# Local attention: the negated row maximum as the exponential's bias, and a token stage of its own

### What is the reference?

```python
h = shift_token(x); q, k, v = split(h @ wqkv, 3)
q = l2norm(q) * qs; k = l2norm(k) * ksc
q, k = rotary_xpos(q, k)
sim = einsum('bhwid,bhwjd->bhwij', q * 8.0, k)       # windows of 64, with the window before
attn = softmax(where(mask, -max, sim)); out = einsum('bhwij,bhwjd->bhwid', attn, v)
x = x + out @ wo
```

### Which lines change?

VectorE's two subtractions go. Its maximum is written negated, and ScalarE's exponential reads the scores from PSUM with that maximum as its bias. Since a bias is one value for each row, there is one exponential of 128 columns for each head, eight in a step instead of two of 512 columns. The factor 8 moves into the rotary table of q. The scores' PSUM banks are now released by the exponentials. ScalarE's first four exponentials are put ahead of the copy and squares of q and k, the last four stay behind them. Token transposition and split become a stage HT, one step ahead of PROJ; the local attention starts a step earlier, so that the FFN starts in the same step as before. On VectorE the clamp moves ahead of the cosines.

```diff
 RING = 4
-L_OFFSET = 3
-L_AFTER_F = 4
+L_OFFSET = 2
+L_AFTER_F = 3
 PREP_X, PREP_F = 14, 6
...
     SCALE_X = float(DX) ** -0.5
-    SCALE_L = 8.0
...
-    L_PROJ, L_ROT, L_SCORE, L_WEIGH, L_OUT = range(5)
+    L_HT, L_PROJ, L_ROT, L_SCORE, L_WEIGH, L_OUT = range(6)
     F_COPY, F_SHIFT, F_STAT, F_NORM, F_UP, F_DOWN = 0, 1, 2, 3, 5, 6
...
         L_AT.append(at)
-        F_AT.append(at + NS - 1)
+        F_AT.append(at + NS)
         at = F_AT[-1] + NS + L_AFTER_F
...
         l_qkt, l_qktc = signal("l_qkt"), signal("l_qktc")
-        l_s, l_max, l_sub, l_exp, l_pt, l_ptc, l_pv, l_rsum, l_o = (
-            signal(n, HL // CH) for n in ("l_s", "l_max", "l_sub", "l_exp", "l_pt", "l_ptc", "l_pv", "l_rsum", "l_o"))
+        l_s, l_max, l_pt, l_ptc, l_pv, l_rsum, l_o = (
+            signal(n, HL // CH) for n in ("l_s", "l_max", "l_pt", "l_ptc", "l_pv", "l_rsum", "l_o"))
+        l_exp = signal("l_exp", HL)
         l_ot, l_otc, l_wo = signal("l_ot"), signal("l_otc"), signal("l_wo")
...
         def bc(ap, shape):
             return ap.to_broadcast(shape)
+
+        def ht_bank(g):
+            return LB_QK if g == 0 else LB_HT
...
                         eng.wait_ge(x_topc.sem, after(x_topc, s))
+                    if s == NS - 1:
+                        eng.wait_ge(l_htc.sem, after(l_htc, s - NS + 2))
                     eng.matmul(ps[:, BIN, 256:384], hT[:, s % HTB, 1, :], wx[:, 2, :], start=True, stop=True)\
...
                 def tokens_T():
-                    s = t - L_PROJ
+                    s = t - L_HT
                     g = layer * NS + s
...
                     if layer == 0 and s == 0:
+                        eng.wait_ge(x_q.sem, after(x_q, NS - 1))
+                    if layer == 0 and s == 1:
                         eng.wait_ge(x_topc.sem, after(x_topc, NS - 1))
                         eng.wait_ge(x_v.sem, after(x_v, NS - 2))
-                    if layer == 0 and s == 1:
+                    if layer == 0 and s == 2:
                         eng.wait_ge(x_v.sem, after(x_v, NS - 1))
-                    eng.transpose(ps[:, LB_HT, 0:128], y_all[:, s, :], ident[:, :]).then_inc(l_ht.sem, 1)
+                    eng.transpose(ps[:, ht_bank(g), 0:128], y_all[:, s, :], ident[:, :]).then_inc(l_ht.sem, 1)
...
                     eng.wait_ge(l_rot.sem, after(l_rot, g))
-                    eng.wait_ge(l_sub.sem, after(l_sub, g - 1))
+                    eng.wait_ge(l_exp.sem, after(l_exp, g - 1))
                     for i in range(2 * INNER // 128):
...
                 def prob_T(c):
...
                     g = layer * NS + s
-                    eng.wait_ge(l_exp.sem, after(l_exp, g, c + 1))
+                    eng.wait_ge(l_exp.sem, after(l_exp, g, (c + 1) * CH))
                     eng.wait_ge(l_o.sem, after(l_o, g - 1, c + 1))
...
                     prob_T(0)
-                if active(L_PROJ):
+                if active(L_HT):
                     tokens_T()
...
                         eng.wait_ge(wf_in, (layer + 1) * (16 * N_WF_IN))
-                        eng.wait_ge(l_sub.sem, after(l_sub, g + NS - 1))
+                        eng.wait_ge(l_exp.sem, after(l_exp, g + NS - 1))
                     if s == 1:
...
                 def tokens_T():
-                    s = t - L_PROJ
+                    s = t - L_HT
                     g, b = layer * NS + s, s % 2
...
                     H = D // 2
-                    eng.activation(hTl[0:H, b, :], ps[0:H, LB_HT, 0:128], ACT.Copy).then_inc(l_htc.sem, 1)
-                    eng.activation(hTl[H:D, b, 1:128], ps[H:D, LB_HT, 0:127], ACT.Copy).then_inc(l_htc.sem, 1)
+                    eng.activation(hTl[0:H, b, :], ps[0:H, ht_bank(g), 0:128], ACT.Copy).then_inc(l_htc.sem, 1)
+                    eng.activation(hTl[H:D, b, 1:128], ps[H:D, ht_bank(g), 0:127], ACT.Copy).then_inc(l_htc.sem, 1)
...
                 def high_part():
-                    s = t - L_PROJ
+                    s = t - L_HT
                     g, b = layer * NS + s, s % VB
...
                 def exps(c):
...
                     g, b = layer * NS + s, s % 2
-                    eng.wait_ge(l_sub.sem, after(l_sub, g, c + 1))
-                    p = prob[:, b, c * CH:(c + 1) * CH, :].rearrange("p a b -> p (a b)")
-                    eng.activation(p, p, ACT.Exp, scale=SCALE_L).then_inc(l_exp.sem, 1)
+                    eng.wait_ge(l_max.sem, after(l_max, g, c + 1))
+                    eng.wait_ge(l_pt.sem, after(l_pt, g - 2, c + 1))
+                    for i in range(CH):
+                        h = c * CH + i
+                        eng.activation(prob[:, b, h, :], ps[:, LB_S + c, i * 128:(i + 1) * 128], ACT.Exp,
+                                       bias=top[:, b, h:h + 1]).then_inc(l_exp.sem, 1)
...
                     qk_T()
-                if active(L_PROJ):
+                if active(L_HT):
                     tokens_T()
...
                     o_T()
+                if active(L_HT):
+                    high_part()
+                if active(L_SCORE):
+                    exps(0)
                 if active(L_PROJ):
-                    high_part()
                     raw_qk()
...
                 if active(L_SCORE):
-                    exps(0)
                     exps(1)
...
         def _(eng):
             begin(eng, x_stat, x_mv, x_ve, x_norm, x_q, x_max, x_rsum, x_o, x_res,
-                  x_stat2, x_mv2, x_ve2, y_in, l_hh, l_hr, l_ss, l_ssc, l_t1, l_add, l_rot, l_max, l_sub, l_rsum, l_o, y_attn,
+                  x_stat2, x_mv2, x_ve2, y_in, l_hh, l_hr, l_ss, l_ssc, l_t1, l_add, l_rot, l_max, l_rsum, l_o, y_attn,
                   f_stat, f_mv, f_ve, f_norm, f_hid)
...
                 def split_tokens():
-                    s = t - L_PROJ
+                    s = t - L_HT
                     g, b = layer * NS + s, s % 2
...
                     eng.tensor_reduce(top[:, b, c * CH:(c + 1) * CH],
-                                      ps[:, LB_S + c, :].rearrange("p (h k) -> p h k", k=128), AX.X, ALU.max)\
+                                      ps[:, LB_S + c, :].rearrange("p (h k) -> p h k", k=128), AX.X, ALU.max, negate=True)\
                        .then_inc(l_max.sem, 1)
-
-                def subtract(c):
-                    s = t - L_SCORE
-                    g, b = layer * NS + s, s % 2
-                    eng.wait_ge(l_max.sem, after(l_max, g, c + 1))
-                    eng.wait_ge(l_pt.sem, after(l_pt, g - 2, c + 1))
-                    eng.tensor_tensor(prob[:, b, c * CH:(c + 1) * CH, :],
-                                      ps[:, LB_S + c, :].rearrange("p (h k) -> p h k", k=128),
-                                      bc(top[:, b, c * CH:(c + 1) * CH].unsqueeze(2), [128, CH, 128]),
-                                      ALU.subtract).then_inc(l_sub.sem, 1)
...
                     squares()
+                    clamp()
                     cosines()
-                    clamp()
-                if active(L_PROJ):
+                if active(L_HT):
                     split_tokens()
...
                     maxima(1)
-                    subtract(0)
-                    subtract(1)
                 if active(L_ROT):
...
     cos, sin = np.cos(ang), np.sin(ang) * sign
-    ropel = np.stack([cos * scale, sin * scale, cos / scale, sin / scale], axis=1)
+    ropel = np.stack([8 * cos * scale, 8 * sin * scale, cos / scale, sin / scale], axis=1)
     H = DX // 2
...
     tq = np.stack([c, c, s, s, -s, -s, c, c], axis=0)
```

### What does the profiler show before the change?

The page is one execution under the profiler, slowest core; times in us unless marked ns, Lnnn a source line. Parts: engine busy times, 40 slices in busy tenths (PEclk is TensorE's granted clock), DMA queues, the critical chain, the costliest instruction groups (busy, mean ns, idle before and its releaser), DMA issues.

```text
span 1048.9 us, 32639 instructions
## 1 busy us (share of the span) xinstructions
PE 949.2 (90%) x12268; PEld 838.3 (80%) x12390; DVE 866.1 (83%) x2021; ACT 640.3 (61%) x1291; POOL 568.9 (54%) x616
## 2 busy tenths in 40 slices
PE   4899899999978999999999899789999999998998
PEld 3788788888856777777777799767777777777998
DVE  3576766677669999999999677699999999997775
ACT  2344434434437777777777566477777777775664
POOL 2444434444346766666666343367766666664553
PEclk9999999999989999999999999999999999999999
DMA  7100000000000000000000000000000000000011
GB/s 214 44 3 2 18 23 3 3 3 3 2 1 2 2 2 2 2 2 2 2 2 2 12 2 2 21 1 2 2 2 2 2 2 2 2 2 1 22 32 32
DMA packets 17754, 12.60 MB, mean 12 GB/s; under 512 B 4884, under 2 KB 16064, under 8 KB 17600
## 3 DMA queue, kind: packets, MB, share of 16 engines
q1 hardware_dynamic: 17600, 10.50, 3.7%
HBM read 8.40 MB, written 2.10 MB: 10 GB/s over the span
## 4 chain that ended last, share of the span: by engine, by line
PE 36%; POOL 36%; issue 22%; DVE 3%; ACT 1%; SPq 1%; DMA 0%; POOLq 0%; DVEq 0%
POOL t L1345 19%; POOL rn L1354 17%; PE ps L656 7%; PE ps L397 6%; PE ps L446 5%; PE ps L343 5%; PE ps L671 4%; PE ps L352 3%; DVE top L967 1%; PE ps L633 1%; PE ps L641 1%; PE ps L416 1%; PE ps L422 1%; PE ps L596 0%; PE ps L560 0%
## 5 line engine op out<-in xcount | busy, mean ns | idle before, releaser
L1345 POOL TENSOR_TENSOR t<-raw,tab 128x512 f32<-128x512 f32 x128 | 195.2, 1546 | 100.0 <-ACT raw L798 90.0
L1354 POOL TENSOR_TENSOR rn<-ssc,nhalf 128x16 f32<-128x16 f32 x64 | 188.0, 2937 | 82.4 <-DVE ssc L1102 82.3
L710 ACT ACTIVATE probX<-ps 128x1024 f32<-128x1024 f32 x64 | 65.6, 1024 | 133.2 <-PE ps L352 133.2
L798 ACT ACTIVATE raw<-ps 128x1024 f32<-128x1024 f32 x64 | 65.6, 1025 | 116.2 <-PE ps L490 116.2
L488 PE MATMUL ps<-wr,hr 128*128 128x512 f32 x192 | 87.1, 454 | 40.0 <-issue 26.0
L656 PE MATMUL ps<-hTf,w 128*128 128x128 f32 (+1 forms) x768 | 98.6, 278 | 0.0
L1224 DVE SCALAR_TENSOR_TENSOR hid<-ps,b,gate 128x128 f32<-128x128 f32 (+1 forms) x192 | 58.6, 342 | 41.7 <-PE ps L656 38.9
L352 PE MATMUL ps<-qT,kT 32*128 32x128 f32 x1024 | 92.3, 297 | 0.0
L1375 POOL TENSOR_TENSOR rstd<-ve,nhalf 128x1 f32<-128x1 f32 x64 | 36.2, 566 | 100.7 <-DVE ve L1204 100.7
L656 PEld LDWEIGHTS ps<-hTf,w 128*128 128x128 f32 (+1 forms) x768 | 88.1, 179 | 0.0
L1128 DVE TENSOR_REDUCE top<-ps 128x4 f32<-128x512 f32 x128 | 82.0, 682 | 6.2 <-PE ps L547 6.2
(11 more groups left out here) (134 smaller groups left out, 2735.5 us busy)
## 6 DMA issues: line engine op xcount, KB each, us to landing
out_dram<-x_all SPq DMA_DIRECT2D x8, 256.0 KB, 2.3
wqkv<-L_ffn_wqkv_dram SPq DMA_DIRECT2D x2, 768.0 KB, 6.8
w<-L_ffn_w_dram SPq DMA_DIRECT2D x2, 341.0 KB
x_all<-x_dram SPq DMA_DIRECT2D x1, 512.0 KB, 5.9
y_all<-ctx_dram SPq DMA_DIRECT2D x1, 512.0 KB, 7.3
wol<-L_ffn_wo_dram SPq DMA_DIRECT2D x2, 256.0 KB, 4.4
x_all<-x_dram SPq DMA_DIRECT2D x1, 256.0 KB, 3.4
y_all<-ctx_dram SPq DMA_DIRECT2D x1, 256.0 KB, 3.7
```

Of the source, the lines that this page charges most:

```text
L1345: eng.tensor_tensor(w[:, :, :, dst], r[:, :, :, src], bc(tab[:, 1:4:2, dst].unsqueeze(2), [128, 2, HL, H2]), ALU.mult)\
L1354: eng.tensor_tensor(rn[:, b, :], ssc[:, b, :], nhalf[:, :], ALU.pow).then_inc(l_rn.sem, 1)
```

### How long did it take before?

| | before |
|---|---|
| time, median of 3 runs | 1051.06 us (1049.92 to 1052.41) |
| profiled execution: time / span | 1050.7 / 1048.9 us |
| PE busy | 949.2 us (90%) |
| DVE busy | 866.1 us (83%) |
| ACT busy | 640.3 us (61%) |
| POOL busy | 568.9 us (54%) |

### Did it help?

Change in run time: +1.3%.

The changed kernel takes 1064.84 us (median of four runs; 1063.98 to 1065.89), against 1050.9 us for the kernel before (four runs, one more than in the table above): a ratio of 1.0132, 95% interval 1.0117 to 1.0147. It is slower by 1.3%, which is more than its uncertainty.

What follows compares the result with a forecast made beforehand. VectorE was taken to fill the 8.78 us step; after the change a loop through shared PSUM banks summed to 8.74 us, so 64 times -0.04 us, about -2.6 us, gave 1048 us, range 1032 to 1064.

Steps and rivals of the forecast that it cites:

- What bounds the kernel before: In a local attention step of 8.78 us, VectorE was claimed to fill it, busy 169.8 of 180 us.
- What the change frees: 1.28 us a step from VectorE, leaving about 7.6 us; PE's work keeps a step from getting much below 8.2 us.
- The loop: Through shared PSUM banks, the next transposition of q and k waits for the last exponential; the way sums to 8.74 us.
- transposition to last score: From the start of the transposition of q and k to the last score: 4.0 us.
- last score to first exponential (wait, maximum, hand-over): After the last score, one maximum on VectorE, as long as half a subtraction pair: 0.64 us.
- first four exponentials: Four exponentials on ScalarE, after the maximum: 1.0 us, at about 0.25 us from start to start.
- copy and squares: ScalarE's copy and squares, between the two groups of four exponentials: together about 1.85 us when overlapped.
- last four, with the tail: ScalarE's four exponentials after the copy and squares, with the last one's tail: 1.1 us.
- hand-overs: All hand-overs on the way from one transposition to the next, estimated at 0.15 us.
- The count: The local attention step comes 64 times; 64 times -0.04 us was forecast as about -2.6 us.
- The strongest way to the other side: If ScalarE's exponentials take 0.28 us from start to start, 0.24 us more a step: 8.98 us, time 1064 us.

### Why was the prediction wrong?

The prediction was 1048 us, with a range of 1032 to 1064 and the largest chance, 0.45, on faster; the kernel went from 1050.9 to 1064.84 us.

**The main cause.** The changed kernel is slower because TensorE may not transpose the next group's q and k into PSUM banks 0 and 1 before the last of eight exponentials has read the scores there. Four of these exponentials, and ScalarE's copy and squares of the next projection, lie ahead of the last four. Before, the subtractions had read the scores 2.1 us ahead of the next transposition (509.96 against 512.05), so these banks held nothing up. Now the release closes a loop of 9.08 us, longer than the 8.78 us in which VectorE had got through its work before. It is shown by the run in which nothing but the place of the transposed q and k changed, with the waits that go with it: in banks 4 and 5, which are free before the last exponentials have ended, the kernel took 1017.97 us, 3.05% less than the kernel before beside it, with all eight exponentials still in it. A run in which two exponentials without a bias stood for the eight took 1016.45 us.

**What bounds the kernel before: right.** VectorE filled the step, at 139.32 of 140 us, though the chain of waits named GpSimd for 36% of the span. It names GpSimd for 36% after the change as well, where GpSimd idles 2.65 us a step waiting for ScalarE's copy. GpSimd follows; it doesn't set the step. The prediction read the windows and the timeline, not that share.

**What the change frees: right.** Without the subtractions VectorE had room, and TensorE's work would have allowed a step of about 8.2 us. With the loop opened, by the transposed q and k in other banks, the step was 8.27 us and TensorE busy 140 of 140 us. VectorE's own need was put too low, without consequence: 8.78 less 1.28 is 7.5 us where the prediction says 7.6, and the changed kernel's VectorE was busy 7.82 us a step (120.57 of 140 us).

**The loop: right in kind, mis-sized by 0.34 us.** This is the step that failed. The prediction saw that the next transposition must wait for the last exponential, and summed the way from one transposition to the next to 8.74 us, just under 8.78; so it forecast a small gain, whose sign hung on 0.04 us. The way took 9.08 us. Term by term:

| from the trace of the changed kernel | forecast | measured |
|---|---|---|
| transposition to last score | 4.00 | 4.00 |
| last score to first exponential (wait, maximum, hand-over) | 0.64 | 0.93 |
| first four exponentials | 1.0 | 1.02 |
| copy and squares | 1.85 | 1.81 |
| last four, with the tail | 1.1 | 1.18 |
| hand-overs (forecast: all; measured: to the transposition) | 0.15 | 0.14 |
| step | 8.74 | 9.08 |

The largest miss is the wait ahead of the maximum, which was put at nothing. The maximum was forecast to start when the scores are there. But VectorE works through its list in order: at the split of the tokens it waits 0.96 us for ScalarE's token copy, which stands behind the copy of the transposed q and k, and the sum of the sines stands behind the split. So a second way leads from the transposition to the maximum, through the token copy, the split and the sum, and it ends 0.21 us after the last score. With the sum moved ahead of the split, that wait was gone from the loop and the kernel took 1054.98 us, 9.9 us less than the changed kernel. Its step was 8.90 us, so even without this miss the loop would have been longer than 8.78. The rest is small: from the maximum's start to the first exponential were 0.72 us instead of 0.64, and the exponentials took 0.10 us more. The wait doesn't come from the new stage: with the new softmax alone, the split in its old place, it was 0.92 us. It comes up once VectorE has less to do and reaches the split before the copy is there.

The exponential was taken from the FFN's gate, 0.36 us; it lasts 0.393 us. The Trainium skill, in "ScalarE: Activation LUTs", section "What ACT_TABLE_LOAD costs", gives about 280 ns + 0.833 ns a column for an instruction whose bias is a column of values, 387 ns for 128; the exponential's 393 ns agrees, and the gate's 364 ns lies 6% below.

**The count.** 64 steps were charged and no gain at the ends. The loss is 0.31 us in each of 62 intervals, 19.3 us, less the roughly 6 us by which the local attentions get going sooner. The kernel with the token stage alone shows 4.0 us of these (its first inverse norm at 298.5 us instead of 300.7, and 100.9 us between the layers instead of 102.7), the one with the new softmax alone 1.6 (299.7 and 102.1). That the stage gains them because it transposes the first tokens while the stage before still runs is likely, but no run shows it by itself.

**The strongest way to the other side** was a slower spacing of the exponentials, 0.28 us, for 1064 us. The time came out there, but by another way, so the agreement is chance: the spacing was about 0.26 us ((1.18 - 0.393) / 3).

**What neither half shows alone.** The softmax alone, in the kernel before, took 1073.72 us; the token stage alone, with the old softmax, took 1074.0 us; both together 1064.84. The two losses have different causes. The softmax alone meets the same loop, at 9.23 us: there ScalarE's copy starts 1.19 us after the first exponential instead of 1.02, at the end of the projection (509.03 against 509.00), which waits for its tokens in the same step. The stage alone makes the projection and its copy earlier, so GpSimd's product with the rotary table starts ahead of VectorE's product with the inverse norms, and VectorE, which is full there, waits 0.48 us a step (1.69 us in place of 1.21). With the copy put behind the squares, VectorE started first and the time fell from 1074.0 to 1049.21 us. In the changed kernel this product of VectorE takes its usual 1.22 us: there the first four exponentials stand ahead of ScalarE's copy, and GpSimd's product starts 1.66 us after VectorE's (515.39 against 513.73). Of the 9.8 us by which the profiled span of the softmax alone exceeds that of the whole change, 6.5 lie in the steps and 4.4 ahead of the local attentions, less 1.1 at the end; of the 10.3 us of the stage alone, 8.4 lie in the steps.

### What carries over to other kernels?

Here, taking work from the full engine gave time only up to the next loop. So before moving an operation, list who holds the buffer that the next step needs, and sum the path from its release back to itself, order of each engine's list included. The subtraction moved to ScalarE also moved the release of two PSUM banks from 2.1 us ahead of the next transposition to 0.14 us ahead of it, and putting that transposition in other banks turned 1.3% slower into 3.05% faster. When such a sum lands within a few hundredths of a microsecond of the old step, as here, the waits left out of it decide, and the forecast should lean to their side.

### What did the runs show of the hardware?

An exponential of 128 columns from PSUM with a bias lasts 0.393 us and follows the one before it after about 0.26 us; one of 512 columns without a bias lasts 0.60 us. So eight in place of two held ScalarE about 0.9 us longer a step (1.02 and 1.18 us against 0.72 and 0.60), though the columns are the same.

VectorE and GpSimd delayed each other in two pairs of instructions that each read two operands from SBUF, and the one that started first was not the one delayed: VectorE's 1.21 us became 1.69 behind a GpSimd product, and GpSimd's inverse norm took 3.81 us when VectorE's cosines were under way as it began, 2.90 us when it began after them. The Trainium skill, "SBUF — State Buffer", section "Who interferes with whom", says that issue order decides who blocks, and that an instruction of VectorE with two SBUF inputs contends with one of GpSimd that reads SBUF; the two pairs agree, with the numbers above. A third doesn't show it: VectorE's sum of the sines, also with two operands in SBUF, ran from 511.40 to 512.62 us inside GpSimd's inverse norm (508.92 to 512.73) and took 1.22 us, as long as VectorE's undelayed product of the same size (1.21).
